# A two-layer attention tower: second layer's heads on 128-row stacks instead of 64-row halves

### What does this kernel compute?

```python
def _L1_attn_ref(x, Wq, Wk, Wv, bq, bk, bv, Wo, bo):      # the second layer's attention
    Q = jnp.einsum('bsd,hde->bhse', x, Wq) + bq[None, :, None, :]
    K = jnp.einsum('bsd,hde->bhse', x, Wk) + bk[None, :, None, :]
    V = jnp.einsum('bsd,hde->bhse', x, Wv) + bv[None, :, None, :]
    scale = 1.0 / math.sqrt(16)
    scores = jnp.einsum('bhqe,bhke->bhqk', Q, K) * scale
    attn = jax.nn.softmax(scores, axis=-1)
    out = jnp.einsum('bhqk,bhke->bqhe', attn, V)
...
h = _L0_tok_ref(x, L0_tok_W)
h = h + _L0_attn_ref(_layernorm(h), ...)                   # 8 heads of 64
h = h + _L0_ffn_ref(_layernorm(h), ...)
h = h + _L1_attn_ref(_layernorm(h), ...)                   # 8 heads of 16
h = h + _L1_ffn_ref(_layernorm(h), ...)                    # 16 experts, top 1
```

### What does the change do?

Each head of the second layer gets a stack of all 128 rows: even heads in `kA` and a new tile `q1`, odd heads in `kB` and `qB`. The rows beside its 49 are zeros in the query stack; in the key stack they hold what was there. Both matmuls of a step read all 128 rows, so that they no longer lie in different halves of the array. Rows 48 to 64 of a query stack are filled with zeros by one more transfer for each head, ahead of the row of maxima. To make room for `q1`, the first layer's outputs `on` hold two chunks (four heads) instead of four, and VectorE waits for the turned chunk before it writes over it.

```diff
-        on = sb("on", [P, T, INNER])
+        on = sb("on", [P, T, 2 * P])
+        q1 = sb("q1", [P, 2, S], F32R)
...
-        stacks1_in = [Counts(sem(f"stacks1_in{n}"), 16 * 5 * 2) for n in range(4)]
+        stacks1_in = [Counts(sem(f"stacks1_in{n}"), 16 * 6 * 2) for n in range(4)]
...
         def k_stack(layer, head):
-            return kB[:, head % 2] if layer == 0 else kA[64 * (head % 2):64 * (head % 2) + 64, head // 2 % 2]
+            return kB[:, head % 2] if layer == 0 else (kA, kB)[head % 2][:, head // 2 % 2]
 
         def q_stack(layer, head):
-            return qB[:, head % 2] if layer == 0 else qA[64 * (head % 2):64 * (head % 2) + 64, head // 2 % 2]
+            return qB[:, head % 2] if layer == 0 else (q1, qB)[head % 2][:, head // 2 % 2]
...
-                             (kk[3 * D1:3 * D1 + 1].rearrange("a (t q) -> a t q", t=T), ones[0:T, :])]
+                             (kk[3 * D1:3 * D1 + 1].rearrange("a (t q) -> a t q", t=T), ones[0:T, :]),
+                             (qq[3 * D1:D0 + 1], qB[D0 + 1:2 * D0 + 2 - 3 * D1, s])]
...
-                turn(seg, f"oT0.{c}.{g}", lambda j: on[:, 4 * g + j, c * P:(c + 1) * P])
+                turn(seg, f"oT0.{c}.{g}", lambda j: on[:, 4 * g + j, c % 2 * P:(c % 2 + 1) * P])
...
-                    qs, ks = q_stack(1, head)[0:3 * D1], k_stack(1, head)[0:3 * D1]
+                    qs, ks = q_stack(1, head), k_stack(1, head)
...
-                last = max_row(layer) + 1
+                last = max_row(0) + 1 if layer == 0 else P
                 mm(bank[:, :], k_stack(layer, head)[0:last, kk], q_stack(layer, head)[0:last, q], start=(layer == 1), stop=True).then_inc(score_filled.sem, 1)
...
             dve.memset(ones[:, :], 1.0).then_inc(prep_dve, 1)
+            dve.memset(kB[64:P, :, :].bitcast(F32), 0.0).then_inc(prep_dve, 1)
+            dve.memset(qB[64:P, :, :].bitcast(F32), 0.0)
+            dve.memset(q1[:, :, :].bitcast(F32), 0.0)
+            dve.wait_ge(prep_dve, 2)
             dve.memset(kB[64:65, :, :].bitcast(F32), 1.0)
...
+                place = head % 4 if layer == 0 else head
+                if layer == 0 and u in (8, 12) and jj == 0:
+
+                    await_drained(dve, seg, f"oT0.{u // 4 - 2}.0", f"oT0.{u // 4 - 2}.1")
```

More of the change, by code:

```diff
@@ L367, in await_stack @@
             signal = stack_in(layer, head)
-            eng.wait_ge(signal.sem, signal.at(b, 16 * (3 * (head // 2 + 1) if layer == 0 else 5 * (head // 4 + 1))))
+            eng.wait_ge(signal.sem, signal.at(b, 16 * (3 * (head // 2 + 1) if layer == 0 else 6 * (head // 4 + 1))))
         @block.sync
@@ L472, in _ @@
             te.wait_ge(load_small, 16 * N_SMALL)
-            te.wait_ge(prep_dve, 4)
+            te.wait_ge(prep_dve, 5)
             for n in range(E):
@@ L973, in normalize @@
                 pool.wait_ge(o_drained.sem, o_drained.at(b, n + 1))
-                o = dst[:, t:t + 2, head * D:(head + 1) * D]
+                place = head % 4 if layer == 0 else head
+                o = dst[:, t:t + 2, place * D:(place + 1) * D]
                 pool.tensor_tensor(o, o, o_r[:, n % 4, :].unsqueeze(2).broadcast_to([P, 2, D]), ALU.mult)\
@@ L1056, in _ @@
             last.then_inc(prep_dve, 1)
-            dve.wait_ge(prep_dve, 2)
+            dve.wait_ge(prep_dve, 3)
             for c in range(NCH):
@@ L1280, in lo_pair, with outputs @@
                     lo_parts(dve, b, layer, u, kt).then_inc(lo_done.sem, 1)
-            def outputs(b, layer, u, jj):
+            def outputs(seg, b, layer, u, jj):
                 D, dst = (D0, on) if layer == 0 else (D1, on1)
@@ L1290, in outputs @@
                 dve.reciprocal(o_r[:, n % 4, :], bank[:, :, 2 * D])
-                dve.tensor_tensor(dst[:, t:t + 2, head * D:(head + 1) * D], bank[:, :, D:2 * D],
+                dve.tensor_tensor(dst[:, t:t + 2, place * D:(place + 1) * D], bank[:, :, D:2 * D],
                                   o_hi[:, n % 2, :, 0:D], ALU.add).then_inc(o_drained.sem, 1)
@@ L1303, in attention @@
                     if unit and kt in OUT_STEPS:
-                        outputs(*unit, OUT_STEPS.index(kt))
+                        outputs(seg, *unit, OUT_STEPS.index(kt))
                     for work in beside:
@@ L1317, in mlp @@
                 for jj in range(2):
-                    outputs(b, 0, 15, jj)
+                    outputs(seg, b, 0, 15, jj)
                 dve.wait_ge(res_ready.sem, res_ready.at(b, 1))
@@ L1366, in segment @@
                     for jj in range(2):
-                        outputs(seg.old, 1, 15, jj)
+                        outputs(seg, seg.old, 1, 15, jj)
                     Beside(switch(seg)).run(LAST_SLOT)
@@ L1383 @@
 N_SMALL = 29
-PREP_DVE = 5
+PREP_DVE = 6
 DVE_LINKS = {"first": 9, "loop": 127, "last": 118}
```

### What does the profiler show before the change?

How to read it: one execution, slowest core, us unless ns; L and a number is a source line. 1 busy time by engine, 2 the same in 40 slices (tenths; PEclk the granted TensorE clock), 3 DMA queues, 4 the chain that set the end, 5 groups by cost and what they waited for, 6 DMA issues and landing times.

```text
span 8268.5 us, 151357 instructions
## 1 busy us (share of the span) xinstructions
PE 6949.0 (84%) x49637; PEld 4366.7 (53%) x49637; DVE 5612.6 (68%) x12599; ACT 3171.6 (38%) x6545; POOL 2965.9 (36%) x2407
## 2 busy tenths in 40 slices
PE   6788888888888888888888888888888887888887
PEld 4556454564645546455464555645556455564553
DVE  5576766767667676676776667766676666767675
ACT  2343443434334343343443434334343343434432
POOL 2343333434334343342433424333243333433332
PEclk8869587795877859778596786967869687696875
DMA  2111121211212112121121211212111121111210
GB/s 57 31 33 38 20 55 22 38 32 28 47 22 39 31 27 55 16 43 33 27 47 18 43 31 26 47 20 47 27 32 39 20 47 27 32 39 20 55 23 7
DMA packets 87000, 277.05 MB, mean 34 GB/s; under 512 B 23686, under 2 KB 29766, under 8 KB 78022
## 3 DMA queue, kind: packets, MB, share of 16 engines
q1 hardware_dynamic: 83910, 258.59, 17.4%
q0 software_dynamic: 2304, 8.39, 0.3%
HBM read 5.28 MB, written 8.39 MB: 2 GB/s over the span
## 4 chain that ended last, share of the span: by engine, by line
PE 54%; DVE 14%; DMA 14%; issue 13%; POOL 2%; SPq 2%; ACT 1%; DVEq 0%; ACTq 0%; POOLq 0%
DMA stacks<-parts 13%; PE bank L655 12%; PE bank L671 8%; PE bank L635 8%; PE bank L672 7%; PE bank L606 5%; PE bank L653 4%; DVE mxh L1271 3%; DVE pr_lo L330 3%; DVE hm L1246 3%; PE bank L509 2%; PE bank L541 2%; PE bank L499 2%; SPq L430 2%; PE bank L713 1%
## 5 line engine op out<-in xcount | busy, mean ns | idle before, releaser
L1271 DVE TENSOR_REDUCE mxh<-bank 128x1 f32<-128x512 f32 x4096 | 2765.0, 687 | 1613.7 <-PE bank L635 1584.7
L867 ACT ACTIVATE pr<-bank 128x512 f32<-128x512 f32 x4096 | 2424.6, 597 | 3061.0 <-PE bank L655 3007.2
L635 PE MATMUL bank<-stacks 128*128 128x512 f32 (+1 forms) x4096 | 2330.4, 591 | 686.7 <-DMA stacks<-parts 330.3
L655 PE MATMUL bank<-stacks 65*128 65x512 f32 (+1 forms) x4096 | 2226.4, 566 | 112.5 <-issue 68.9
L330 POOL TENSOR_TENSOR pr_lo<-pr 128x1024 bf16<-128x1024 f32 x1024 | 1942.7, 1897 | 686.8 <-ACT pr L867 683.6
L975 POOL TENSOR_TENSOR on<-on,o_r 128x32 f32<-128x32 f32 (+1 forms) x1024 | 724.4, 707 | 3635.8 <-DVE on L1291 3635.8
L671 PE MATMUL bank<-v,pr 128*128 128x129 bf16 (+1 forms) x16384 | 1746.8, 212 | 93.1 <-DVE pr_lo L330 48.1
L671 PEld LDWEIGHTS bank<-v,pr 128*128 128x128 bf16 x16384 | 1330.3, 104 | 836.2 <-issue 796.0
L672 PE MATMUL bank<-v,pr_lo 128*128 128x129 bf16 (+1 forms) x16384 | 1710.1, 209 | 0.0
L635 PEld LDWEIGHTS bank<-stacks 128*128 128x128 f32 (+1 forms) x4096 | 990.0, 248 | 1221.5 <-DVE mxh L1271 647.2
L672 PEld LDWEIGHTS bank<-v,pr_lo 128*128 128x128 bf16 x16384 | 1365.8, 105 | 0.0
(11 more groups left out here) (156 smaller groups left out, 4384.1 us busy)
## 6 DMA issues: line engine op xcount, KB each, us to landing
stacks<-parts SPq DMA_DIRECT2D x384, 512.0 KB, 6.3
stacks<-parts SPq DMA_DIRECT2D x256, 128.0 KB
stacks<-parts SPq DMA_DIRECT2D x256, 64.0 KB
stacks<-mrow SPq DMA_DIRECT2D x512, 2.0 KB
out<-hm POOLq DMA_DIRECT2D x16, 512.0 KB, 5.6
stacks<-ones SPq DMA_DIRECT2D x128, 4.0 KB
xin<-in_x SPq DMA_DIRECT2D x16, 116.0 KB, 2.0
pe_sb<-in_pe SPq DMA_DIRECT2D x1, 512.0 KB
```

The source lines that it names most:

```text
L635: mm(maxb[k % 2][:, :], qs[:, t * P:(t + 1) * P], ks[:, g * HALF:(g + 1) * HALF], start=True, stop=True).then_inc(max_filled.sem, 1)
L655: mm(bank[:, :], k_stack(layer, head)[0:last, kk], q_stack(layer, head)[0:last, q], start=(layer == 1), stop=True).then_inc(score_filled.s ...
L867: act.activation(pr[:, u % 2, kt, :], score[k % 2][:, :], ACT.Exp, scale=SCALES[layer]).then_inc(exp_done.sem, 1)
L1271: dve.tensor_reduce(mxh[:, head % 2, n // 2, n % 2:n % 2 + 1], maxb[k % 2][:, :], AX_X, ALU.max)\
```

### How long did it take before?

| | before |
|---|---|
| median of 3 runs | 8252.75 us (8252.53 to 8255.94) |
| the profiled execution, its time and span | 8270.38 us, span 8268.5 us |
| granted TensorE clock, mean | 0.761 |
| TensorE matmul, weight load: busy | 6949.0 us (84%), 4366.7 us (53%) |
| VectorE, ScalarE, GpSimd: busy | 5612.6 us (68%), 3171.6 us (38%), 2965.9 us (36%) |
| chain that ended last: PE, DVE, DMA, issue | 54%, 14%, 14%, 13% |
| stacks from parts in this chain | 13% |

### What did the forecast say?

It took second-layer units to be bound by VectorE with short waits for TensorE at clock 0.50. Saving (9.52 - 9.0) x 256, about 135 us, gave 8,115 us, 8 times in 10 between 7,950 and 8,370.

### Did it help?

Change in run time: -4.6%.

The changed kernel took 7871.35 us (median of 4 runs, 7863.48 to 7890.21) beside 8252.64 us (8245.67 to 8255.94) for the kernel before on the same chip: 381 us less, ratio 0.9542 with a 95% interval of 0.9523 to 0.9562.

The account below looks back on a forecast made before the run.

Parts of the forecast that it names:

- That the clock would rise: Second layer: full-row matmuls in turn would lift TensorE's granted clock from 0.50 to about 0.8 on average.
- cold stretches: Parts of the second layer still at the low clock, raising the mean unit from 8.6 us to about 9.0 us.
- doubled work: Second layer: 128-row matmuls run one after the other, eight more matmul times per unit on TensorE, expected to lift its clock.
- the time saved per unit: Second layer: a unit falls from 9.52 to about 9.0 us; over 256 units, about 135 us less.
- warm unit: A second-layer unit (one head, half of the queries) at the raised clock, VectorE waiting less: put at 8.6 us.
- Value matmuls at the higher clock: Value matmuls between scores and maxima would shorten like 512-column matmuls, shown at 0.50 us in place of 0.79.
- The slower side: Second layer's clock stays low: a unit 12.1 us, about 8,900 us in all; slower by over 0.2% had chance 0.31.
- One more transfer lands ahead of its use: Second-layer stacks: the added transfer of 17 rows per head lands before it is needed; counted as small.
- The fills at the start: Three fills of zeros stand once at the start of the kernel; counted as small.
- the wait for turned outputs: The wait for turned outputs comes long after they are turned; counted as small.

### Why the prediction had the direction right and the size wrong

The prediction was a gain of about 135 us, to 8,115 us, and 8 times in 10 between 7,950 and 8,370; the gain was 381 us, to 7871.35 us.

**Main cause of the measured outcome.** The second layer's score and maximum matmuls had read 49 and 48 rows, side by side in two halves of the array, and TensorE's clock stood at 0.50 (1.2 GHz) there. Reading all 128 rows in turn put it at 1.00 (2.4 GHz) in the steady part of the layer. With its answers coming sooner, VectorE went from 84% to 96% busy in that part, and a unit (one head, half of the queries) from 9.51 to 8.13 us. That the clock does it, and not the order of the matmuls, shows in a kernel whose score and maximum filled halves of 64 rows side by side: its units took 9.51 us at clock 0.50, 8.85 at 0.69 and 8.56 at 0.84. With the same 128-row layout, order and transfers, but only 48 and 49 rows read, the clock was 0.50, a unit took 11.40 us and the kernel 8759 us: the rows alone are worth 888 us. Over an image the second layer fell by 24.8 us, over all 16 images by 390 us; the stretch that follows it, in which its last scores still run, gave 51 us, and 63 us were lost in the stage ahead of it, where the first maximum now waits longer for transfers.

**That the clock would rise: right, and by about as much as was forecast.** The prediction put the clock at 0.8 on average in this layer and allowed cold stretches. Over the 16 intervals of the layer it was 0.87 (0.55 before). In the first six, with the embedding beside them, it was 0.79, in the next eight 0.97; six of 90 steady units fell to 0.83 and took 8.9 us. The Trainium skill ("TensorE: Matmul & The Clock Gate", Part 1: The HAM clock gate) names two states, half rate and full rate, and the trace agrees: its clock records hold 0.50 and 1.00 alone, and a value between them is the mean of a stretch in which the level changes.

**Reason for the rise: wrong as it was put.** The prediction spoke of "doubled work". Twice the matmul time with few rows lifted nothing: with few rows in turn, or with every score of the kernel before issued twice, TensorE showed 11.46 and 11.96 of 12 us busy, its clock stayed at 0.50, and the kernel was 6% slower. The same page of the Trainium skill says that the gate follows how busy TensorE has been. Read as the busy share of the matmul row this does not hold here: 11.96 of 12 us went with 0.50, and 9.38 of 12 us, with 128 rows, with 1.00. Full rows without the turn (64 and 64 side by side) left the clock at 0.50 in most of the steady part (17 of 90 units were above) and gave 0.7%. So the clock came out near the forecast by a reason that the runs do not bear out, which is luck.

**The step that failed: the time saved per unit.** The sum had (9.52 - 9.0) us x 256 units = 135 us, with 8.6 us for a warm unit. Measured, the mean of the 16 intervals of an image went from 12.06 to 10.51 us, so 1.55 us were saved per unit and not 0.52. Two things were mis-sized. First, the warm unit is 8.13 us and not 8.6, and the steady part was warm nearly throughout (mean 8.18 us, where 9.0 was forecast): VectorE is busy 7.8 us in it and idle 0.3, where the prediction left 0.7 idle. Its 7.9 us of work were near the measured 7.8, though 9.74/12 of 9.52 is 7.7. Second, the sum took every unit to be a steady one of 9.52 us, 2,440 us in all, and the layer took 3,033 us. The six intervals beside the embedding are longer, and they gained more each: 10.2 us together per image (86.4 to 76.2), 1.7 us each.

**Value matmuls at the higher clock: wrong, and of no weight.** They were said to shorten like the 512-column matmuls. The 16 of a group started about 29 ns apart before and start about 26 ns apart now. The 512-column matmuls in turn did shorten, from 0.42 us apart (few rows, clock 0.50) to 0.22 (128 rows, clock 1.00).

**The slower side, cold at 12.1 us per unit and 8,900 us in all: it did not come, and it was priced somewhat high.** The kernel with few rows in turn is this case: 11.40 us per unit and 8759 us, 1.9 us more per unit where 2.6 had been put. The price of the turn at the low clock is real, and the change pays off only because the rows come with it.

**"One more transfer lands ahead of its use": wrong.** For the first head of the second layer in each image it lands last, and the first maximum waits for it: from the first issue to this maximum it is 9.63 us instead of 6.10. The stage is 3.9 us longer per image (84.3 to 88.3), 63 us in all. Taken out of the kernel with few rows, the transfer was worth 33 us (8759 to 8726 us). It is not that there is one more: with a sixth transfer of 16 rows instead of 17, in the kernel with halves of 64 rows, the first maximum came after 6.68 us. The fills at the start cost nothing that shows (92.1 us to the first half maximum in both kernels), nor does the wait for turned outputs (217.6 and 218.3 us for the last 14 intervals of the first layer, which scatter between 215.0 and 219.1 us over all the kernels run).

**What stays open.** Why the clock goes with rows and turn together: the runs show which forms of matmul went with which level, in this kernel, and no more. And whether a fill of 16 rows would give the changed kernel its 3 us per image back was not run.

### What carries over to other kernels?

A stage whose matmuls read few rows may look full on TensorE and run at half clock: read the granted clock of the stage beside the busy share, and look at what the engine whose work cannot shrink is waiting for. Rows of zeros can be worth more than the pairing of two small matmuls in halves of the array, if the clock rises with them, as it did here; but the turn without the rows cost 6%, so try both together and read the clock. When rows are padded, look at which transfer the first use waits for: keep the fill out of it, or try another number of rows, as 16 rows here landed 3 us sooner than 17.

### What did the runs show of the hardware that was not expected?

- Matmuls of 128 rows x 512 columns in turn were at granted clock 1.00, the same ones with 48 and 49 rows read at 0.50, with a fuller matmul row (11.46 as against 9.38 of 12 us).
- The rows that did it multiply zeros: 79 of the 128 rows of the query stacks are zeros.
- Two matmuls in different halves of the array, 48 and 49 rows or 64 and 64, stood at 0.50 in the steady part (with 64 and 64, all but 17 of 90 units), although together the latter cover all 128 rows.
- Value matmuls of 33 columns hardly noticed the clock: about 29 ns apart at 0.50 and 26 ns at 1.00.
- A transfer of 17 rows of 4 KB went in 18 packets, one of 16 rows in 32. Issued as the last of six, the first let the first maximum start 9.63 us after the first issue, the second 6.68 us.
